# A recommendation tower on one core: pairwise projections as plain fp32 matmuls of 64 contraction rows in two row tiles, in place of hi/lo pairs of 128

## The chip, the cores and the metric

One core of a Trainium2 chip runs the whole program. The metric is the device time of one execution in microseconds (us), from the first instruction to the last; lower is better.

## The reference

For each of 2048 samples, 32 embedding rows of 64 numbers are gathered, one from each of 32 tables. Every pair of fields i < j (496 pairs) has its own 64 x 64 matrix; the pair's score is the bilinear form of the two embeddings. The 496 scores and 16 dense features go through three dense layers.

```python
e = jnp.stack([tbl_0[ids[:, 0]], ..., tbl_31[ids[:, 31]]], axis=1)   # (2048, 32, 64)
p = e[:, ids_x, :]                                # first field of each of the 496 pairs
q = e[:, ids_y, :]                                # second field
pw = jnp.einsum('bpi,pij->bpj', p, w)             # w: (496, 64, 64)
z = jnp.einsum('bpj,bpj->bp', pw, q)
h = jnp.concatenate([z, dense_ctx], axis=1)       # (2048, 512)
h = jnp.maximum(h @ W_top1 + b_top1, 0.0)         # 512 -> 512
h = jnp.maximum(h @ W_top2 + b_top2, 0.0)         # 512 -> 256
y = h @ W_top3                                    # 256 -> 1
```

All numbers are fp32.

## The kernel before

The batch is cut into 4 tiles (`TILES`) of 512 samples (`TB`). Samples lie along the free dimension, embedding elements along the partitions. Two neighbouring fields make a "twin": field 2m in partitions 0 to 63, field 2m+1 in 64 to 127. The stages of one tile:

- **Gather** (GpSimd, L340 to L351). For each of 16 turns k, 8 indirect DMAs bring the rows of twin m = 15 - k for 512 samples into a ring of 8 buffers `rows`. The ids of the tile are loaded by GpSimd first (L336).
- **Turn** (`turn`, L603). Four transposes (L607) put the twin into the PSUM bank `desk_ps`; ScalarE copies it to `vT` (L453).
- **Split of the embeddings** (ScalarE L464, L468, L480; VectorE L560, L563). Each source field i gets a hi part (rounded to the format fp32r) and a lo part (the rest), and each stands twice, in both halves of the partitions of `mov`.
- **Split of the weights** (ScalarE L435 to L444, VectorE L550). In tile 0, `w_ring` gets the hi part of each matrix in partitions 0 to 63 and the lo part in 64 to 127, group by group (8 chunks each, 30 groups). SyncE stores each group in DRAM (`w_split`, L367) and loads it again into a ring of 8 in tiles 1 to 3 (L374).
- **Project** (`project`, L622). A chunk is one source field against one twin, 128 output columns. It takes two fp32r matmuls of 128 contraction rows and 512 columns (L646), accumulated in one PSUM bank: weights hi|lo times source hi, then times source lo. Two chunks make a unit (124 a tile); the units rotate over three PSUM buffers `proj` of two banks (`PROJ_RING`). Eight chunks a tile are "odd": the pairs inside a twin, four matmuls each.
- **Multiply** (VectorE, L574, L581). `prod` = `proj` times the target twin, a unit of 128x1024 in one or two instructions, into a ring of 8. A unit of `project` waits for the multiply of the unit three before.
- **Reduce** (`reduce`, L650). A step is two units: four fp32 matmuls (L657) of 128 rows, 32 output columns and 512 moving columns, with 0/1 weights `sel`, each to its own 32 partitions of `z_ps`. Each adds the partitions of two pairs into two rows of the bank. 62 steps a tile in four banks' worth (`z_copy`, L498).
- **Tower** (`tower`, L662). Seven items a tile: six of four full fp32 matmuls (L678, L685), one small (L690). Items of tile t run within tile t+1; those of the last tile are the tail.

The order on every engine comes from one list, `tile_schedule` (L111): tile 0 has its own list, with the weight split (P, Q, K) among the work; tiles 1 to 3 run one body in a loop (`over_tiles`, L316), in which waits are on a register's value. On TensorE the steady pattern is two steps of project units (16 matmuls), then two reduces (8 matmuls), with a turn or a tower item among the projections now and then. A turn of the next tile starts when the body begins again.

Of the kernel before, what the change touches and what calls it, by code (L numbers as in the profile page):

```python
# [8 lines left out]
P = 128  # L29
# [4 lines left out]
SOURCES = FIELDS - 1  # L34


def pair_row(i, j):

    return i * (2 * FIELDS - i - 1) // 2 + j - i - 1


def chunk_order():


    chunks = []
# [12 lines left out]
ZBANKS = 4
TWIN_CHUNKS = [c for c in CHUNKS if c[0] == "twin"]
ODD = FIELDS // 4  # L60
LAG = 2
WG = 8
WGROUPS = len(TWIN_CHUNKS) // WG
SPLITS = WGROUPS // 2
WCOLS = WG * P
MLP = H1 // P + H2 // P + 1


def chunk_pairs(chunk):

    kind, i, m = chunk
    if kind == "twin":
        return [(i, 2 * m), (i, 2 * m + 1)]
    return [(4 * m, 4 * m + 1), (4 * m + 2, 4 * m + 3)]


def z_row(c, half):

    bank, step, group = c // (STEP * SLOTS), c % (STEP * SLOTS) // STEP, c % STEP
    return bank * P + 32 * group + 2 * step + half  # L80


def dense_row(d):

    return (ZBANKS - 1) * P + 32 * (d // 4) + 28 + d % 4


GATHER_RING, MOV_RING, W_RING, RAW_RING, PROJ_RING, PROD_RING = 8, 8, 8, 2, 3, 8
KEEP_FROM = 1
EARLY_FIRST, EARLY = 6, 4  # L90
LATER_FIRST, LATER = 2, 1
W_AHEAD = 6


def with_lo_halves(events, first):


    early, later = (EARLY_FIRST, LATER_FIRST) if first else (EARLY, LATER)
    out, due = [], []
    for ev in events:  # L100
        out.append(ev)
        if ev[0] == "T":
            due.append((ev[1], later if ev[1] >= early else 0))
        elif ev[0] in "AB":
            due = [(k, left - 1) for k, left in due]
        out += [("L", k) for k, left in due if left <= 0]
        due = [(k, left) for k, left in due if left > 0]
    return out


def tile_schedule(first):  # L111

    group_end = {}
    seen = 0
    for c, chunk in enumerate(CHUNKS):
        if chunk[0] == "twin":
            seen += 1
            if seen % WG == 0:
                group_end[seen // WG - 1] = c // STEP  # L130

    def first_step(k):

        return min(c for c, (_, i, _) in enumerate(CHUNKS) if i <= FIELDS - 1 - 2 * k) // STEP

    def arrives(k):

        return 2.9 * (k + 1) + 2.7

    if first:  # L140
        ev = [("P", 0), ("T", 0), ("P", 1), ("Q", 0), ("T", 1), ("K", 0), ("Q", 1), ("K", 1), ("P", 2), ("T", 2),
              ("Q", 2), ("K", 2)]
# [621 lines left out]
```

## Time and profile before

| | |
|---|---|
| median of 3 runs | 922.78 us (922.12 to 925.37) |
| span of the profiled execution | 921.2 us |
| TensorE busy (matmul) | 857.1 us, 93% |
| VectorE busy | 707.6 us, 77% |
| ScalarE busy | 375.2 us, 41% |
| GpSimd busy | 505.2 us, 55% |
| moved by DMA | 90.99 MB, mean 99 GB/s |

The profiled execution has no time of its own beside its span; the span lies 1.6 us below the median of the runs. Busy time is the union of an engine's records. Matmuls overlap in the array, so the mean duration of one is longer than the distance from one to the next, and distances between starts are the better price. An fp32 matmul leaves two MATMUL records and two LDWEIGHTS records, an fp32r matmul or a transpose one of each: the 992 reduce matmuls are x1984 in the profile, the 1920 fp32r matmuls of the twin chunks x1920.

### The profile page before, as it was taken

To read this page: it belongs to the slowest core of one execution; us is meant where nothing else is said; L and a number is where in the kernel's file an instruction comes from. 1 tells how busy PE (TensorE), PEld (TensorE's weight loads), DVE (VectorE), ACT (ScalarE), POOL (GpSimd) and SP (SyncE) were. 2 spreads that over 40 slices of the span, in tenths; PEclk is the share of its full clock that TensorE was granted. 3 is DMA by queue.
4 is the path that set the end of the run, shared out by engine and by line. 5 is a ranking of instruction groups with operands and counts; after the bars stand their busy time and mean duration, and the time that the engine had idled before them with its cause. 6 is when DMAs were issued, how large, how long until landed. Compare 5 with 4: busy or idle time off the path is not lost.

```text
span 921.2 us, 13633 instructions
## 1 busy us (share of the span) xinstructions
PE 857.1 (93%) x4544; PEld 494.4 (54%) x4544; DVE 707.6 (77%) x752; ACT 375.2 (41%) x571; POOL 505.2 (55%) x522
## 2 busy tenths in 40 slices
PE   0257999899999999999999999999999999999998
PEld 0135555555555555655545655556555565555553
DVE  2357899888856888888857888888867788888860
ACT  2645676544057443222248432421228434242202
POOL 5777777677777776763337775773327772000000
PEclk9978999999999999999999999999999999999999
DMA  3451555345431543331331433432221433222000
GB/s 87 117 189 45 164 162 154 103 160 185 120 94 27 165 117 96 115 114 58 88 97 27 143 118 112 110 107 78 80 100 24 132 106 101 92 92 69 1 1 1
DMA packets 37058, 90.99 MB, mean 99 GB/s; under 512 B 10992, under 2 KB 11008, under 8 KB 36864
## 3 DMA queue, kind: packets, MB, share of 16 engines
q1 hardware_dynamic: 19600, 70.93, 22.8%
q0 software_dynamic: 16512, 17.07, 9.1%
q10 hardware_dynamic: 880, 2.10, 0.7%
q8 instruction: 43, 0.70, 0.3%
q14 instruction: 23, 0.19, 0.1%
HBM read 74.32 MB, written 15.74 MB: 98 GB/s over the span
## 4 chain that ended last, share of the span: by engine, by line
PE 85%; POOL 6%; issue 4%; DVE 3%; ACT 2%; DMA 1%; DVEq 0%; ACTq 0%; POOLq 0%
PE proj L646 51%; PE z_ps L657 24%; POOL rows L347 6%; PE desk_ps L607 3%; PE proj L678 3%; PE desk_ps L678 2%; PE desk_ps L685 2%; DVE mov L560 1%; DVE prod L581 1%; DMA ids_sb<-ids 1%; DVE prod L574 1%; ACT mov L464 0%; PE proj L685 0%; ACT h_sb L491 0%; ACT vT L453 0%
## 5 line engine op out<-in xcount | busy, mean ns | idle before, releaser
L347 POOL DMA_INDIRECT rows<-tbl,ids_sb x512 | 502.1, 981 | 252.1 <-issue 172.8
L574 DVE TENSOR_TENSOR prod<-proj,vT 128x1024 f32<-128x1024 f32 x416 | 485.7, 1215 | 89.5 <-PE proj L646 87.9
L646 PE MATMUL proj<-mov,w_ring 128*128 128x512 f32 x1920 | 506.4, 409 | 6.6 <-DVE prod L574 3.9
L646 PEld LDWEIGHTS proj<-mov,w_ring 128*128 128x128 f32 x1920 | 352.0, 191 | 179.5 <-issue 67.9
L657 PE MATMUL z_ps<-prod,sel 128*32 128x512 f32 x1984 | 239.2, 599 | 0.4 <-DVE prod L581 0.4
L453 ACT ACTIVATE vT<-desk_ps 128x512 f32<-128x512 f32 x64 | 38.2, 596 | 390.9 <-PE desk_ps L607 307.7
L560 DVE TENSOR_TENSOR mov<-vT,mov 64x512 fp32r<-64x512 f32 x124 | 85.6, 690 | 59.7 <-ACT mov L464 50.3
L657 PEld LDWEIGHTS z_ps<-prod,sel 128*32 128x32 f32 x1984 | 51.5, 109 | 119.5 <-issue 84.7
L581 DVE TENSOR_TENSOR prod<-proj,vT 128x512 f32<-128x512 f32 x128 | 83.1, 682 | 17.4 <-PE proj L646 16.8
L607 PE MATMUL desk_ps<-ident,rows 128*128 128x128 f32 x256 | 42.1, 290 | 53.7 <-DMA rows<-tbl,ids_sb 51.9
L464 ACT ACTIVATE mov<-vT 64x512 fp32r<-64x512 f32 x124 | 78.1, 629 | 7.2
L468 ACT ACTIVATE mov<-mov 64x512 fp32r<-64x512 f32 x124 | 78.0, 629 | 3.5
L607 PEld LDWEIGHTS desk_ps<-ident,rows 128*128 128x128 f32 x256 | 32.3, 147 | 69.8 <-DMA rows<-tbl,ids_sb 35.3
L480 ACT ACTIVATE mov<-mov 64x512 fp32r<-64x512 f32 x92 | 58.0, 630 | 10.0 <-DVE mov L560 7.3
L646 PE MATMUL proj<-mov,w_odd_sb 128*128 128x512 f32 x128 | 37.3, 414 | 0.0
L646 PEld LDWEIGHTS proj<-mov,w_odd_sb 128*128 128x128 f32 x128 | 24.4, 193 | 10.0 <-issue 4.8
L441 ACT ACTIVATE w_ring<-w_ring 64x1024 fp32r<-64x1024 f32 x15 | 15.8, 1055 | 33.1 <-DVE w_ring L550 30.8
L678 PE MATMUL proj<-z_sb,w_sb 128*128 128x512 f32 x64 | 29.0, 594 | 0.3 <-ACT z_sb L506 0.3
L678 PE MATMUL desk_ps<-z_sb,w_sb 128*128 128x512 f32 x64 | 29.0, 596 | 0.0
L581 DVE TENSOR_TENSOR prod<-proj,v_odd 128x512 f32<-128x512 f32 x32 | 21.9, 684 | 6.2 <-PE proj L646 6.0
L685 PE MATMUL desk_ps<-h_sb,w_sb 128*128 128x512 f32 x56 | 25.6, 599 | 0.0
L550 DVE TENSOR_TENSOR w_ring<-w_raw,w_ring 128x1024 fp32r<-128x1024 f32 x15 | 18.2, 1215 | 6.8 <-ACT w_ring L435 6.7
(32 smaller groups left out, 179.3 us busy)
## 6 DMA issues: line engine op xcount, KB each, us to landing
w_ring<-w_split SPq DMA_DIRECT2D x90, 512.0 KB, 3.3
w_split<-w_ring SPq DMA_DIRECT2D x30, 512.0 KB, 5.9
rows<-tbl,ids_sb POOLq DMA_INDIRECT x512
w_raw<-w_twin SPq DMA_DIRECT2D x15, 512.0 KB, 4.2
w_sb<-w ACTq DMA_DIRECT2D x1, 1024.0 KB
w_odd_raw<-w_odd ACTq DMA_DIRECT2D x2, 256.0 KB, 5.7
w_sb<-w ACTq DMA_DIRECT2D x1, 512.0 KB
ids_sb<-ids POOLq DMA_DIRECT2D x4, 64.0 KB, 2.2
```

The source lines that it names most:

```text
L347: pool.indirect_dma_start(rows[:, k % GATHER_RING, blk, half * EMBED:(half + 1) * EMBED], None, tables[field], bass.IndirectOffsetOnAxis(a ...
L464: last = act.activation(mov[own(i), mov_slot(i), 0, :], vT[own(i), m, :], ACT.Copy)
L468: act.activation(mov[other(i), mov_slot(i), 0, :], mov[own(i), mov_slot(i), 0, :].bitcast(fp32), ACT.Copy).then_inc(s_src_hi, 1)
L480: act.activation(mov[other(i), mov_slot(i), 1, :], mov[own(i), mov_slot(i), 1, :].bitcast(fp32), ACT.Copy).then_inc(s_src_lo, 1)
L560: dve.tensor_tensor(mov[own(i), mov_slot(i), 1, :], vT[own(i), m, :], mov[own(i), mov_slot(i), 0, :].bitcast(fp32), ALU.subtract).then_inc ...
L574: dve.tensor_tensor(prod[:, u % PROD_RING, :, :], proj[u % PROJ_RING][:, :, :], vT[:, a[2]:b[2] + 1:b[2] - a[2], :], ALU.mult).then_inc(s_ ...
L581: last = dve.tensor_tensor(prod[:, u % PROD_RING, n, :], proj[u % PROJ_RING][:, n, :], target, ALU.mult)
L607: last = pe.transpose(desk_ps[:, blk * P:(blk + 1) * P], rows[:, k % GATHER_RING, blk, :], ident[:, :])
L646: last = pe.matmul(proj[u % PROJ_RING][:, n, :], lhsT=wt, rhs=mov[:, mov_slot(src), part, :], start=(x == 0), stop=(x == len(passes) - 1))
L657: last = pe.matmul(z_ps[32 * q:32 * q + 32, :], lhsT=sel[:, slot, :], rhs=prod[:, (2 * t + q // 2) % PROD_RING, q % 2, :], start=(slot == ...
L678: last = pe.matmul(mlp_ps, lhsT=w1_sb[:, G, n * P:(n + 1) * P], rhs=z_sb[:, G, :], start=(G == 0), stop=(G == ZBANKS - 1))
L685: last = pe.matmul(mlp_ps, lhsT=w2_sb[:, G, c * P:(c + 1) * P], rhs=h1_sb[:, G, :], start=(G == 0), stop=(G == H1 // P - 1))
```

## The change

The program becomes one flat list of events over all tiles, and the projections change their form:

- A twin unit is now both fields of a source twin a against one target twin m: two plain fp32 matmuls of 64 contraction rows, 128 output columns and 512 moving columns. The first uses partitions 0 to 63 of the weights and of `vT`, the second 64 to 127, each to its own PSUM bank. There are 120 twin units a tile. Four "lone" units a tile hold the 16 pairs inside the twins: four fp32 matmuls each of 64 rows and 64 output columns, in two row tiles. 124 units a tile, as before.
- Nothing is split in hi and lo; `mov`, `w_ring`, `w_split` and all that fills them go. All weights (120 x 64 KB) are loaded once, in five pieces, by SyncE.
- VectorE has only the multiplies: one 128x1024 instruction a unit, the target twin read twice.
- SyncE loads the ids of tile 0 ahead of everything, and those of the others once; GpSimd has only the gathers. The ring of 8 `rows` is refilled without a pause between tiles.
- `z_sb` has two buffers; `sel` is a window on one small strip.
- Order: a visit is four units, then a turn or a tower item if one is due, then two reduces of the visit before. The first four turns of a tile lie in the last four visits of the tile before. In tile 0, turns stand just ahead of the units that need them.

```diff
+def schedule():
+    out = []
+    turn_visit = {k: (PHASE[TWINS - 1 - k] - 6) // VISIT for k in range(EARLY, TWINS)}
+    free = [v for v in range(3, VISITS - EARLY) if v not in turn_visit.values()]
+    for t in range(TILES):
+        for u in range(UNITS):
+            if t == 0:
+                for k in range(TWINS):
+                    at = PHASE[TWINS - 1 - k] if k else 0
+                    if u == (at if k <= 5 else at - 2):
+                        out.append(("T", 0, k))
+            out.append(("U", t, u))
+            if u % VISIT < VISIT - 1:
+                continue
+            v = u // VISIT
+            if t:
+                out += [("T", t, k) for k in range(EARLY, TWINS) if turn_visit[k] == v]
+                out += [("M", t - 1, n) for n in range(MLP) if free[n] == v]
+            if t < TILES - 1 and v >= VISITS - EARLY:
+                out.append(("T", t + 1, v - (VISITS - EARLY)))
+            for n in (2 * v - 2, 2 * v - 1):
+                if n >= 0:
+                    out.append(("R", t, n))
+                elif t:
+                    out.append(("R", t - 1, QUADS + n))
...
+            sp.dma_start(ids_sb[:, 0, :], ids[:, 0, :]).then_inc(s_ids[0], 16)
+            sp.wait_ge(s_ids[0], 16)
...
+                sp.dma_start(w_sb[:, lo:hi, :], w_twin[:, lo:hi, :]).then_inc(s_w[g], 16)
...
-            def turned(tile, k):
-                for i in mine:
-                    last = act.activation(mov[own(i), mov_slot(i), 0, :], vT[own(i), m, :], ACT.Copy)
...
-            def weights_lo(j):
-
-                dve.wait_ge(s_whi, j + 1)
-                dve.tensor_tensor(w_ring[:, (2 * j + 1) % W_RING, :], w_raw[:, j % RAW_RING, :],
-                                  w_ring[:, 2 * j % W_RING, :].bitcast(fp32), ALU.subtract).then_inc(s_wlo, 1)
...
+                if kind == "twin":
+                    target = vT[:, m:m + 1, :].to_broadcast([P, 2, TB])
+                else:
+                    dve.wait_ge(s_vlone, t * LONES + LONES - a)
+                    target = v_lone[:, :, :]
+                dve.tensor_tensor(prod[:, U % PROD_RING, :, :], proj[U % PROJ_RING][:, :, :],
+                                  target, ALU.mult).then_inc(s_prod, 1)
...
+            def project(t, u):
+                kind, a, m = UNIT_LIST[u]
+                U = t * UNITS + u
+                wait(pe, s_prod, U - PROJ_RING + 1)
+                into = proj[U % PROJ_RING]
+                if kind == "twin":
+                    if m == TWINS - 1:
+                        pe.wait_ge(s_vt, t * TWINS + TWINS - a)
+                        if t == 0:
+                            pe.wait_ge(s_w[W_GROUP[a]], 16)
+                    x = w_at(a, m)
+                    pe.matmul(into[:, 0, :], lhsT=w_sb[0:EMBED, x, :], rhs=vT[0:EMBED, a, :], start=True, stop=True)
+                    pe.matmul(into[:, 1, :], lhsT=w_sb[EMBED:P, x, :], rhs=vT[EMBED:P, a, :],
+                              start=True, stop=True).then_inc(s_proj, 1)
+                    return
...
-                    passes = [(wt, src, part) for wt, src in parts for part in range(2)]
-                    for x, (wt, src, part) in enumerate(passes):
-                        last = pe.matmul(proj[u % PROJ_RING][:, n, :], lhsT=wt, rhs=mov[:, mov_slot(src), part, :],
-                                         start=(x == 0), stop=(x == len(passes) - 1))
+                    b = 4 * a + 2 * n
+                    pe.matmul(into[EMBED:P, n, :], lhsT=w_lone_sb[0:EMBED, a, n, :], rhs=vT[0:EMBED, b, :],
+                              start=True, stop=True)
+                    last = pe.matmul(into[0:EMBED, n, :], lhsT=w_lone_sb[EMBED:P, a, n, :],
+                                     rhs=vT[EMBED:P, b + 1, :], start=True, stop=True)
                 last.then_inc(s_proj, 1)
```

The order on TensorE late in tile 0, before: 16 fp32r matmuls (`proj<-mov,w_ring`), 8 reduce matmuls (`z_ps`), and a turn (`desk_ps<-ident,rows`) with projections on both sides of it.

```order
L646 MATMUL proj<-mov,w_ring 128x512 x16
L657 MATMUL z_ps<-prod,sel 32x512 x8
L646 MATMUL proj<-mov,w_ring 128x512 x4
L607 MATMUL desk_ps<-ident,rows 128x128 x4
L646 MATMUL proj<-mov,w_ring 128x512 x12
L657 MATMUL z_ps<-prod,sel 32x512 x8
```

The same engine after, early in tile 1: L354 and L355 are the two row tiles of a unit, four units stand between reduces (L375), and the turn (L339) stands between the last unit and the reduces.

```order
L354 MATMUL proj<-vT,w_sb 128x512
L355 MATMUL proj<-vT,w_sb 128x512
L354 MATMUL proj<-vT,w_sb 128x512
L355 MATMUL proj<-vT,w_sb 128x512
L354 MATMUL proj<-vT,w_sb 128x512
L355 MATMUL proj<-vT,w_sb 128x512
L354 MATMUL proj<-vT,w_sb 128x512
L355 MATMUL proj<-vT,w_sb 128x512
L339 MATMUL desk_ps<-ident,rows 128x128 x4
L375 MATMUL z_ps<-prod,sel 32x512 x8
```

So 16 matmuls between reduces have become 8, and turns and tower items no longer have projections on both sides.

VectorE in tile 0, before: multiplies (`prod`) with the splits of weights (`w_ring`, L550) and of embeddings (`mov`, L560) between them.

```order
L574 TENSOR_TENSOR prod<-proj,vT 128x1024 x4
L550 TENSOR_TENSOR w_ring<-w_raw,w_ring 128x1024
L574 TENSOR_TENSOR prod<-proj,vT 128x1024 x4
L560 TENSOR_TENSOR mov<-vT,mov 64x512 x2
L574 TENSOR_TENSOR prod<-proj,vT 128x1024 x2
L581 TENSOR_TENSOR prod<-proj,vT 128x512 x2
```

And after, the first rows behind its memsets:

```order
L324 TENSOR_TENSOR prod<-proj,vT 128x1024 x6
L324 TENSOR_TENSOR prod<-proj,v_lone 128x1024
L324 TENSOR_TENSOR prod<-proj,vT 128x1024 x22
L324 TENSOR_TENSOR prod<-proj,v_lone 128x1024
```

Only multiplies are left on VectorE, one for each unit.

## Rows read from the trace of the kernel before

**Rows 1.** Chain of work that ended last: shares of the span by line

```profile
PE proj L646 51%; PE z_ps L657 24%; POOL rows L347 6%; PE desk_ps L607 3%; PE proj L678 3%; PE desk_ps L678 2%; PE desk_ps L685 2%; DVE mov L560 1%; DVE prod L581 1%; DMA ids_sb<-ids 1%; DVE prod L574 1%; ACT mov L464 0%; PE proj L685 0%; ACT h_sb L491 0%; ACT vT L453 0%
```

**Rows 2.** Busy time by stretch, tile 1: stretch, length, engines, clock, DMA share, GB/s

```profile
259.10:471.10 212.00, 211.27 (x1137) 121.62 (x1135) 171.51 (x183) 82.21 (x132) 127.02 (x131) 1.00 0.33 96
```

**Rows 3.** TensorE in order of time, tile 1: start, length, line, records

```profile
402.75 1.92 PE L657 MATMUL z_ps<-prod,sel 128*32 128x512 f32 x16
404.60 3.96 PE L646 MATMUL proj<-mov,w_ring 128*128 128x512 f32 x16
408.49 1.92 PE L657 MATMUL z_ps<-prod,sel 128*32 128x512 f32 x16
410.35 1.90 PE L646 MATMUL proj<-mov,w_ring 128*128 128x512 f32 x7
```

**Rows 4.** The same, cut off at 405.2 us

```profile
404.60 0.98 PE L646 MATMUL proj<-mov,w_ring 128*128 128x512 f32 x3
```

**Rows 5.** Weight loads of the reduces at 402.75 us, in order of time

```profile
402.74 0.16 PEld L657 LDWEIGHTS z_ps<-prod,sel 128*32 128x32 f32 x8 [0.35 <-DVE prod L574]
403.20 0.13 PEld L657 LDWEIGHTS z_ps<-prod,sel 128*32 128x32 f32 x4 [0.30 <-issue]
403.63 0.13 PEld L657 LDWEIGHTS z_ps<-prod,sel 128*32 128x32 f32 x4 [0.30 <-issue]
```

**Rows 6.** The tail in order of time, TensorE and its weight loads

```profile
894.11 1.06 PE L657 MATMUL z_ps<-prod,sel 128*32 128x512 f32 x8
...
895.56 1.07 PE L657 MATMUL z_ps<-prod,sel 128*32 128x512 f32 x8 [0.39 <-DVE prod L581]
...
900.10 3.60 PE L678 MATMUL proj<-z_sb,w_sb 128*128 128x512 f32 x8
900.10 0.19 PEld L678 LDWEIGHTS proj<-z_sb,w_sb 128*128 128x128 f32 x1 [0.24 <-issue]
...
903.53 3.60 PE L678 MATMUL desk_ps<-z_sb,w_sb 128*128 128x512 f32 x8
```

**Rows 7.** TensorE in order of time around a turn, tile 3

```profile
839.45 3.06 PE L646 MATMUL proj<-mov,w_ring 128*128 128x512 f32 x12
842.35 0.60 PE L607 MATMUL desk_ps<-ident,rows 128*128 128x128 f32 x4
...
843.81 1.93 PE L657 MATMUL z_ps<-prod,sel 128*32 128x512 f32 x16
```

**Rows 8.** VectorE in order of time, tile 1

```profile
403.70 6.87 DVE L574 TENSOR_TENSOR prod<-proj,vT 128x1024 f32<-128x1024 f32 x6
```

**Rows 9.** Chain of work in order of time: its piece on the ids

```profile
1.43 6.29 DMA ids_sb<-ids
```

**Rows 10.** Tile 0 in order of time: first gathers, turns 6 and 7

```profile
7.99 0.99 POOL L347 DMA_INDIRECT rows<-tbl,ids_sb  x1 [5.10 <-DMA ids_sb<-ids]
...
9.28 0.94 POOL L347 DMA_INDIRECT rows<-tbl,ids_sb  x1 [0.30 <-issue]
...
81.72 1.11 PE L607 MATMUL desk_ps<-ident,rows 128*128 128x128 f32 x4 [4.23 <-DMA rows<-tbl,ids_sb]
...
92.63 0.65 PE L607 MATMUL desk_ps<-ident,rows 128*128 128x128 f32 x4
```

**Rows 11.** Tile 0 in order of time around 180 us

```profile
179.45 1.23 DVE L550 TENSOR_TENSOR w_ring<-w_raw,w_ring 128x1024 fp32r<-128x1024 f32 x1 [1.78 <-ACT w_ring L435]
...
181.86 3.39 PE L646 MATMUL proj<-mov,w_ring 128*128 128x512 f32 x8 [2.34 <-DVE prod L574]
```

**Rows 12.** DMA issues: count, KB each, median us to landing

```profile
w_ring<-w_split SPq DMA_DIRECT2D x90, 512.0 KB, 3.3
w_split<-w_ring SPq DMA_DIRECT2D x30, 512.0 KB, 5.9
...
ids_sb<-ids POOLq DMA_DIRECT2D x4, 64.0 KB, 2.2
```

More of the change, by code:

```diff
@@ L60, with unit_order @@
[L60 to L65, printed above, removed]
-MLP = H1 // P + H2 // P + 1
-def chunk_pairs(chunk):
-    kind, i, m = chunk
+def unit_order():
+    units = []
+    for a in range(TWINS - 1, -1, -1):
+        units += [("twin", a, m) for m in range(TWINS - 1, a, -1)]
+        if a % 4 == 0:
+            units.append(("lone", a // 4, None))
+    return units
+UNIT_LIST = unit_order()
+UNITS = len(UNIT_LIST)
+QUADS = UNITS // 2
+SLOTS = 16
@@ L483, in tower, with turned @@
-            def tower(tile, n, banks):
-                mlp_ps = banks[n]
-                wait(act, s_tower, tile, MLP, n + 1 - MLP)
+            def turned(t, k):
+                m = TWINS - 1 - k
+                act.wait_ge(s_turn, t * TWINS + k + 1)
+                if t:
+                    mine = max(n for n, (kind, a, x) in enumerate(UNIT_LIST)
+                               if kind == "twin" and m in (a, x) or kind == "lone" and m // 4 == a)
+                    act.wait_ge(s_prod, (t - 1) * UNITS + mine + 1)
+                act.activation(vT[:, m, :], desk_ps[:, :], ACT.Copy).then_inc(s_vt, 1)
+                if m % 4 == 0:
+                    h = m // 4
+                    before = t * UNITS + UNIT_LIST.index(("lone", (h + 1) % LONES, None))
+                    if h == LONES - 1:
+                        before -= UNITS
+                    wait(act, s_prod, before + 1)
+                    act.wait_ge(s_vt, t * TWINS + k + 1)
+                    for n in range(2):
+                        b = m + 2 * n
+                        act.activation(v_lone[EMBED:P, n, :], vT[EMBED:P, b, :], ACT.Copy)
+                        last = act.activation(v_lone[0:EMBED, n, :], vT[0:EMBED, b + 1, :], ACT.Copy)
+                    last.then_inc(s_vlone, 1)
@@ L597, in _ @@
+            for kind, t, n in EVENTS:
+                if kind == "U":
+                    multiply(t, n)
         @block.tensor
@@ L662, in tower @@
-            def tower(tile, n, banks):
-                mlp_ps = banks[n]
-                tail = banks is tail_desks
-                if tail:
-                    wait(pe, s_act, tile, MLP, n + (n == MLP - 1) - MLP)
-                elif n == 0 or n >= 3:
-                    wait(pe, s_act, tile, MLP, n + 1 - MLP)
+                    wait(pe, s_z, t * ZBANKS + bank)
+                for q in range(4):
+                    U = t * UNITS + 2 * n + q // 2
+                    last = pe.matmul(z_ps[32 * q:32 * q + 32, :], lhsT=sel[:, 30 - 2 * slot:62 - 2 * slot],
+                                     rhs=prod[:, U % PROD_RING, q % 2, :],
+                                     start=(slot == 0), stop=(slot == SLOTS - 1 or n == QUADS - 1))
```

577 lines of the change are left out of this document (158 added, 419 removed).

## The prediction

> **What bounds the kernel now.** I read the chain of waits first: the projections (51%), the reduces (24%), the turns and the tower, all on TensorE, make most of it [rows 1]. The busy times by stretch say the same of one tile in the loop: 211.3 of 212.0 us for TensorE, 171.5 for VectorE, at a granted clock of 1.00 [rows 2]. So a tile of the loop costs what TensorE's instructions cost, and the question is the price of each kind. That comes from starts in order of time. Two steps repeat every 5.74 us: 16 projection records take 3.89 us and two reduces 1.85 us [rows 3]. Inside a block of projections a record costs (1.90 - 0.98) / 4 = 0.23 us [rows 3, 4], so 16 of them are 3.68 us and going in and out of the block costs 0.21. The reduces show something else that matters here. Eight fp32 matmuls leave 16 records, and their weight loads come in bursts: eight at 402.74, four at 403.20, four at 403.63, the next block at 404.60 [rows 5]. That is four pass pairs of some 0.43 us in which four matmuls run side by side in different columns of the array, and 1.85 - 4 x 0.43 = 0.14 us for the change of form. A full fp32 matmul, alone in the array, takes (903.53 - 900.10) / 4 = 0.858 us, two pass pairs of 0.429 [rows 6].
>
> Tile 0 is different: until turn 7 TensorE waits for gathers (at 81.72 for 4.23 us), and from 92.63 on it has a backlog [rows 10].
>
> **The change, part by part.**
>
> *Projection of a unit.* Removed: four fp32r matmuls, 4 x 0.23 = 0.92 us. Added: two fp32 matmuls in two row tiles. No row shows two row tiles at once. Bounds: 0.858 us, if they run fully side by side (no row has one fp32 matmul of 512 columns that is faster than that, so it can't be less), and 1.716 us, if they run one after the other. I take 0.858, from the row that it is nearest to: the reduces, also fp32, also 512 columns, also parts of the array, overlap four times with nothing lost but the 0.14 us of the block [rows 5]. Going in and out of a block of four units costs between 0.14 (reduces) and 0.21 us (projections before); I take 0.17. A visit of four units and two reduces is then 4 x 0.858 + 0.17 + 1.85 = 5.45 us against 5.74. A lone unit has two matmuls after each other in each row tile, 1.716 us.
>
> *Turns.* With its neighbours of the same form a turn costs 843.81 - 839.45 - 3.89 = 0.47 us now [rows 3, 7]. It will stand between two other forms, so one more change: +0.14, 0.61 us. For the 8 turns inside the projections of tile 0 it is two changes. Tower items get one more change each, 7 x 0.14 = 1.0 us a tile. Bounds for a change: 0 and 0.28.
>
> *A tile of the loop, before*, by this method: 512 records x 0.23 = 117.8; 31 blocks x 0.21 = 6.5; 31 x 1.85 = 57.5; 16 turns x 0.47 = 7.5; tower 6 x 3.43 + 0.6 = 21.1; sum 210.4, with 1.6 us of waits left to the 212.0 measured. *After*: 120 x 0.858 = 103.0; 4 x 1.716 = 6.9; 31 x 0.17 = 5.3; 57.5; 16 x 0.61 = 9.8; tower 22.1; sum 204.6. So only 7.4 us a tile, 3.5%.
>
> *VectorE.* Six 128x1024 multiplies in 6.87 us, of which the last runs 1.2, are 1.13 us each [rows 8]. 124 x 1.13 = 140 us a tile in place of 171.5, under 204.6. Reading the same twin twice moves as many elements, so I cost it at nothing. Within a visit VectorE needs 4 x 1.13 = 4.5 of 5.45 us. Three buffers let TensorE run ahead: the fourth unit of a visit needs the multiply of the first, which ends at some 0.858 + 0.16 + 1.2 = 2.3 us, and starts at 2.6. That is covered by 0.3 us; if a multiply came later, this start is what moves.
>
> *Splits.* The embedding splits lie on VectorE and ScalarE, beside TensorE, and are worth nothing in the loop. In tile 0 the weight splits do hold TensorE: a multiply waits behind the split at 179.45, and TensorE stands for 2.34 us [rows 11]. From turn 7 to the start of tile 1 (92.63 to 259.10, 166.5 us) the same prices as above give some 152 us; the rest is such waits, and it goes.
>
> *Weights and DMA.* 90 loads and 30 stores of 512 KB go [rows 12]; the chain holds none of them [rows 1], so they cover nothing up and their going is worth nothing. In their place 7.9 MB are loaded at the start, beside the gathers. The first piece (1 MB) is needed at turn 1, the second at turn 6. Landings may be late by a few us in the first 45 us, but what paces the turns is the issue, 0.94 + 0.30 = 1.24 us a gather [rows 10], 10 us a turn.
>
> *Start.* The ids took 6.29 us beside other loads, and the gathers began at 7.99 [rows 9, 10]; the median landing of such a load is 2.2 us [rows 12]. Alone, ahead of the weights, I expect the first gather at 4, so turn 7 at 88.6 (bounds: no gain, 4 us).
>
> *Gathers later.* 128 x 1.24 = 159 us a tile, under 204.6, and now without a pause for ids. Tile 1's turn 4 has its rows at some 4 + 160 + 50 = 214 us and is due at 246. No stall.
>
> *Tile 0 from turn 7:* 101 twin units x 0.858 = 86.7; 3 lone 5.1; 26 visits x (1.85 + 0.17) = 52.6; 13 turns x 0.61 = 7.9 and 8 x 0.14 = 1.1; sum 153.4. Tile 1 starts at 88.6 + 153.4 = 242.0 (259.1 before). Three tiles: 3 x 204.6 less the four turns that no tile follows, 2.4: 611.4, so the last two reduces begin at 853.4 (894.1 before). The tail was 921.2 - 894.1 = 27.1; the 0.4 us wait for a multiply in it goes [rows 6]: 26.7. **Span 880.1 us** against 921.2: 17 us from tile 0, 24 from the loop (the four turns among them). The median of the runs lies 1.6 above the span: 881.7, say 882.
>
> **The rivals.**
>
> *One row tile a pass pair behind the other (slower).* If TensorE starts matmuls strictly in program order and can't pass one that waits for its row tile, then low and high passes of the first matmul run before the second one starts: still two pass pairs a unit in the middle of a block, but one more at its end. Price 0.43 x 124 blocks = +53 us: 880 + 53 + 1.6 = 935 us, 1.3% slower. It decides from 0.33 us a block on. For it: the program puts each matmul whole behind the last. Against: it does so with the four of a reduce too, and they would then take four or five pass pairs and not two [rows 5].
>
> *No overlap at all (slower).* 480 x 0.858 + 16 x 1.716 = +439 us: about 1321 us. Against: again the reduces; for: only columns were seen to overlap, and two row tiles add into two banks at once.
>
> *Weight loads not hidden.* If a row tile's next load had to wait for its running matmul, each pass pair would be 0.19 us longer [rows 6], 0.38 a unit, 496 x 0.38 = +188: 1070 us. The row is against it: the load at 900.10 starts with the matmul that has just begun in all rows, and four matmuls keep their 3.43 us. The Trainium skill, page TensorE: Matmul & The Clock Gate (Part 3: Packing small matmuls — row/col tiling), says that a weight load overlaps a running matmul only in other row groups; by that rule the time is this rival's, and this trace disagrees. The same section measured four row tiles at 3.07 times one, not 4; an estimate from that page is 1.12 us a unit, +128 us, and no run here shows it.
>
> *Another engine takes over the pace.* If VectorE's margin of 0.3 us is not there and visits stay at 5.74 us, 124 x 0.29 = +36: 918 us, hardly faster than now. For it: VectorE is 83% busy in a visit. Against: it has 0.9 us a visit to catch up, and each turn adds.
>
> **How the numbers follow.** Forecast 78%; VectorE's pace 4%; staggered 6%; no overlap 8%; loads not hidden 4%. Its own range: below, 0.03 x 124 = 4 us for blocks and 64 x 0.14 = 9 for changes that cost nothing, 868; above, 4 us for blocks, 9 for dearer changes, 4 for a start that isn't earlier, and up to 31 if a pass pair with 128-column loads carries the excess that an fp32r record has over half a pass pair (0.23 - 0.2145, twice, times 992), though not all at once: 913. The range over all takes in VectorE's pace and the stagger: 866 to 938. A measurement of this kernel can tell 0.5% (4.6 us) from no change. Faster by over 0.5%: 0.78; within: 0.04; slower: 0.18.
>
> **What would show it.** In the loop of the new profile: weight loads of the projections in pairs (two row tiles) every 0.43 us, visits 5.45 us apart, VectorE at 140 us a tile; tile 1 starting near 242 us and the last reduces near 853; the first gather near 4 us. I am wrong if the two row tiles start 0.43 us apart or more, if a visit is over 5.74 us, or if TensorE waits for multiplies in every visit.

## The result and the profile after

| | before | after |
|---|---|---|
| median | 923.07 us (922.12 to 925.37, 4 runs) | **886.74 us** (885.79 to 888.95, 4 runs) |
| ratio | | 0.9605 (0.9587 to 0.9624) |
| span of the profiled execution | 921.2 us | 885.8 us |

The change saves 36 us, 4.0%; the forecast was 882 us, and its range of 866 to 938 holds the result. Four parts of the span can be set against the forecast. TensorE's turn 7 is at 84.34 us (before 92.63 [rows 10], forecast 88.6). Tile 1 starts at 238.87 (before 259.10, forecast 242.0). The loop, from there to the start of the last two reduces, takes 616.0 us (before 635.0, forecast 611.4). The tail takes 31.0 us (before 27.1, forecast 26.7). The loop of before holds 48 turns and that of after 44, since four turns of tile 1 (0.59 us each) now lie in tile 0; the forecast had this too.

The page of the profile after: busy time of the engines, the chain of waits by line, and the groups of the two row tiles and of the multiply.

```profile
PE 837.1 (95%) x4544; PEld 300.2 (34%) x4544; DVE 574.6 (65%) x499; ACT 113.9 (13%) x185; POOL 484.3 (55%) x518
...
PE proj L354 48%; PE z_ps L375 25%; PE desk_ps L388 6%; POOL rows L201 6%; PE desk_ps L339 4%; PE proj L362 3%; PE desk_ps L395 3%; PE proj L388 1%; PE proj L355 1%; PE proj L395 0%; DMA rows<-tbl,ids_sb 0%; ACT z_sb L291 0%; PE desk_ps L401 0%; DMA ids_sb<-ids 0%; ACT h_sb L277 0%
...
L324 DVE TENSOR_TENSOR prod<-proj,vT 128x1024 f32<-128x1024 f32 x480 | 555.6, 1216 | 266.8 <-PE proj L355 266.6
...
L354 PE MATMUL proj<-vT,w_sb 64*128 64x512 f32 x960 | 454.7, 611 | 3.6 <-issue 2.2
L355 PE MATMUL proj<-vT,w_sb 64*128 64x512 f32 x960 | 454.8, 611 | 0.0
```

TensorE is still the bound, now at 95% and with no VectorE step in its chain (in [rows 1] three such steps had 1% each). L354 and L355, the two row tiles, are each busy for 455 us, yet TensorE's whole busy time is 837: they lie over each other. L355 never waited by itself. ScalarE and VectorE have lost their splits.

The loop's price list, TensorE in order of time: one visit, a turn, and tower item 0.

```profile
400.80 1.92 PE L375 MATMUL z_ps<-prod,sel 128*32 128x512 f32 x16
402.66 0.69 PE L354 MATMUL proj<-vT,w_sb 64*128 64x512 f32 x1
402.66 0.69 PE L355 MATMUL proj<-vT,w_sb 64*128 64x512 f32 x1
403.19 0.59 PE L354 MATMUL proj<-vT,w_sb 64*128 64x512 f32 x1
403.20 0.59 PE L355 MATMUL proj<-vT,w_sb 64*128 64x512 f32 x1
403.62 0.59 PE L354 MATMUL proj<-vT,w_sb 64*128 64x512 f32 x1
...
405.34 0.59 PE L354 MATMUL proj<-vT,w_sb 64*128 64x512 f32 x1
...
405.76 0.59 PE L354 MATMUL proj<-vT,w_sb 64*128 64x512 f32 x1
...
406.29 1.92 PE L375 MATMUL z_ps<-prod,sel 128*32 128x512 f32 x16
...
411.78 0.66 PE L339 MATMUL desk_ps<-ident,rows 128*128 128x128 f32 x4
412.37 1.49 PE L375 MATMUL z_ps<-prod,sel 128*32 128x512 f32 x12
...
468.08 3.70 PE L388 MATMUL desk_ps<-z_sb,w_sb 128*128 128x512 f32 x8
471.72 1.49 PE L375 MATMUL z_ps<-prod,sel 128*32 128x512 f32 x12
```

The two row tiles start at most 0.01 us apart, and pass pairs follow each other in 0.43 us, so a unit costs 0.858 us. The first pair of a block takes 0.53 (402.66 to 403.19) and so does the last, up to the reduces (405.76 to 406.29): 0.10 for going in and 0.10 for going out. A block is 3.63 us, a visit 5.49 (5.74 before [rows 3]), a turn 0.59, tower item 0 3.64.

Weight loads of that block, in order of time; the last bracket is the wait for the unit three before.

```profile
402.65 0.18 PEld L354 LDWEIGHTS proj<-vT,w_sb 64*128 64x128 f32 x1 [0.84 <-DVE prod L324]
402.66 0.18 PEld L355 LDWEIGHTS proj<-vT,w_sb 64*128 64x128 f32 x1
...
403.62 0.19 PEld L354 LDWEIGHTS proj<-vT,w_sb 64*128 64x128 f32 x1 [0.24 <-issue]
...
405.11 0.18 PEld L354 LDWEIGHTS proj<-vT,w_sb 64*128 64x128 f32 x1 [0.44 <-DVE prod L324]
```

At 403.62 a load starts together with a pass of its own row tile and costs nothing: the next pass starts on its beat at 404.05. The load of the fourth unit (405.11) waits for VectorE's multiply of the first unit, but its matmul still starts on time at 405.34. VectorE in order of time at this place; the first of the three is that multiply.

```profile
403.83 3.48 DVE L324 TENSOR_TENSOR prod<-proj,vT 128x1024 f32<-128x1024 f32 x3 [0.87 <-PE proj L355]
```

Busy time by stretch: tile 1 of the loop (columns as in [rows 2]), then three stretches of the tail.

```profile
238.87:445.02 206.15, 206.15 (x1141) 74.07 (x1137) 143.39 (x124) 28.16 (x47) 139.57 (x148) 1.00 0.13 25
...
856.60:859.40 2.80, 0.15 (x4) 0.00 (x0) 0.00 (x0) 2.35 (x4) 0.00 (x0) 1.00 0.00 0
859.40:862.00 2.60, 2.55 (x3) 1.15 (x4) 0.00 (x0) 0.00 (x0) 0.00 (x0) 0.52 0.00 0
862.00:864.00 2.00, 2.00 (x5) 0.91 (x4) 0.00 (x0) 0.00 (x0) 0.00 (x0) 0.78 0.00 0
```

In the loop TensorE has no idle time left (211.27 of 212.00 before [rows 2]). In the tail something new stands: 2.7 us in which only ScalarE works, and then a granted clock of 0.52 and 0.78. The same place in order of time, TensorE:

```profile
853.11 3.64 PE L375 MATMUL z_ps<-prod,sel 128*32 128x512 f32 x32
859.45 5.37 PE L388 MATMUL desk_ps<-z_sb,w_sb 128*128 128x512 f32 x8 [2.71 <-ACT z_sb L291]
864.66 3.60 PE L388 MATMUL proj<-z_sb,w_sb 128*128 128x512 f32 x8
```

TensorE waits 2.71 us for the copies of `z`, and the first tower item takes 5.21 us where the later ones take 3.43 [rows 6]. The x32 record holds four reduces; the last two begin 1.72 us into it, at 854.83, which is where the 31.0 us of the tail are counted from.

The start, in order of time:

```profile
0.75 0.42 SPq L209 DMA_DIRECT2D ids_sb<-ids  x1
...
2.95 1.10 POOL L201 DMA_INDIRECT rows<-tbl,ids_sb  x1 [1.48 <-DMA ids_sb<-ids]
```

The first gather stands at 2.95 us, not at 7.99 [rows 10], since the ids are now loaded first and alone.

### The profile page after: what moved, and what is told of

Its sections match the earlier page's. It is cut to its first block, busy times and chain, and to the rows that moved or that the text cites. A ratio compares the mean times of both kernels' runs of the same rounds, so it can differ in the third digit from the quotient of the medians.

```text
span 885.8 us, 11091 instructions
## 1 busy us (share of the span) xinstructions
PE 837.1 (95%) x4544; PEld 300.2 (34%) x4544; DVE 574.6 (65%) x499; ACT 113.9 (13%) x185; POOL 484.3 (55%) x518
## 4 chain that ended last, share of the span: by engine, by line
PE 91%; POOL 6%; issue 2%; DMA 0%; ACT 0%
PE proj L354 48%; PE z_ps L375 25%; PE desk_ps L388 6%; POOL rows L201 6%; PE desk_ps L339 4%; PE proj L362 3%; PE desk_ps L395 3%; PE proj L388 1%; PE proj L355 1%; PE proj L395 0%; DMA rows<-tbl,ids_sb 0%; ACT z_sb L291 0%; PE desk_ps L401 0%; DMA ids_sb<-ids 0%; ACT h_sb L277 0%
## 5 line engine op out<-in xcount | busy, mean ns | idle before, releaser
L324 DVE TENSOR_TENSOR prod<-proj,vT 128x1024 f32<-128x1024 f32 x480 | 555.6, 1216 | 266.8 <-PE proj L355 266.6
L201 POOL DMA_INDIRECT rows<-tbl,ids_sb x512 | 483.6, 945 | 225.0 <-issue 152.1
L354 PE MATMUL proj<-vT,w_sb 64*128 64x512 f32 x960 | 454.7, 611 | 3.6 <-issue 2.2
L355 PE MATMUL proj<-vT,w_sb 64*128 64x512 f32 x960 | 454.8, 611 | 0.0
L354 PEld LDWEIGHTS proj<-vT,w_sb 64*128 64x128 f32 x960 | 169.6, 188 | 274.1 <-issue 139.6
L375 PE MATMUL z_ps<-prod,sel 128*32 128x512 f32 x1984 | 239.6, 601 | 0.0
L355 PEld LDWEIGHTS proj<-vT,w_sb 64*128 64x128 f32 x960 | 169.6, 188 | 0.0
L375 PEld LDWEIGHTS z_ps<-prod,sel 128*32 128x32 f32 x1984 | 52.3, 109 | 139.0 <-issue 90.7
L339 PE MATMUL desk_ps<-ident,rows 128*128 128x128 f32 x256 | 44.0, 297 | 39.2 <-DMA rows<-tbl,ids_sb 39.1
L339 PEld LDWEIGHTS desk_ps<-ident,rows 128*128 128x128 f32 x256 | 28.3, 146 | 88.8 <-issue 88.8
L388 PE MATMUL desk_ps<-z_sb,w_sb 128*128 128x512 f32 x112 | 53.4, 620 | 2.7 <-ACT z_sb L291 2.7
L388 PEld LDWEIGHTS desk_ps<-z_sb,w_sb 128*128 128x128 f32 x112 | 20.8, 195 | 34.3 <-issue 34.3
L362 PE MATMUL proj<-vT,w_lone_sb 64*64 64x512 f32 x64 | 30.8, 602 | 0.0
L364 PE MATMUL proj<-vT,w_lone_sb 64*64 64x512 f32 x64 | 30.8, 602 | 0.0
L324 DVE TENSOR_TENSOR prod<-proj,v_lone 128x1024 f32<-128x1024 f32 x16 | 19.6, 1224 | 12.2 <-PE proj L364 11.8
L266 ACT ACTIVATE v_lone<-vT 64x512 f32<-64x512 f32 x32 | 20.1, 627 | 1.6
L267 ACT ACTIVATE v_lone<-vT 64x512 f32<-64x512 f32 x32 | 20.1, 630 | 0.4
L395 PEld LDWEIGHTS desk_ps<-h_sb,w_sb 128*128 128x128 f32 x56 | 10.1, 189 | 15.1 <-issue 15.1
```

The lines of the kernel that those rows point to most:

```text
L201: pool.indirect_dma_start(rows[:, k % GATHER_RING, blk, half * EMBED:(half + 1) * EMBED], None, tables[field], bass.IndirectOffsetOnAxis(a ...
L266: act.activation(v_lone[EMBED:P, n, :], vT[EMBED:P, b, :], ACT.Copy)
L324: dve.tensor_tensor(prod[:, U % PROD_RING, :, :], proj[U % PROJ_RING][:, :, :], target, ALU.mult).then_inc(s_prod, 1)
L339: last = pe.transpose(desk_ps[:, blk * P:(blk + 1) * P], rows[:, k % GATHER_RING, blk, :], ident[:, :])
L354: pe.matmul(into[:, 0, :], lhsT=w_sb[0:EMBED, x, :], rhs=vT[0:EMBED, a, :], start=True, stop=True)
L355: pe.matmul(into[:, 1, :], lhsT=w_sb[EMBED:P, x, :], rhs=vT[EMBED:P, a, :], start=True, stop=True).then_inc(s_proj, 1)
```

## The experiments

Five questions were open: whether the tail is what it looks like; whether the two row tiles really overlap for the whole gain; what a change of form costs; how thin VectorE's margin is; and how much of the gain has nothing to do with the form of the projections. Ratios are to the kernel before, each run beside it on its own chip. It had medians of 923.07 to 923.68 us there, so differences to the changed kernel, which was measured beside the first of these, can be off by some 0.6 us.

**The tail (version a1, from the changed kernel).** The tower's wait for the last copy of `z` goes back to the fourth matmul of item 0, as the kernel before had it.

```diff
                 if n == 0:
                     pe.wait_ge(s_par, 80)
-                    pe.wait_ge(s_z, (t + 1) * ZBANKS)
-                    pe.wait_ge(s_dense[t % 2], (t // 2 + 1) * 64)
+                    pe.wait_ge(s_z, (t + 1) * ZBANKS - 1)
                 if n < H1 // P:
                     for G in range(ZBANKS):
+                        if n == 0 and G == ZBANKS - 1:
+                            pe.wait_ge(s_z, (t + 1) * ZBANKS)
+                            pe.wait_ge(s_dense[t % 2], (t // 2 + 1) * 64)
```

> The changed kernel, but the first tower item waits for the last z copy (and the dense rows) only ahead of its fourth matmul and not ahead of its first. Theory: in the tail TensorE stands 2.7 us for that copy and then runs its next matmuls at 0.86 us a record in place of 0.43 until the clock is back, so both go: the first item starts at some 856.8 and takes 3.4 us, span 885.8 - 4.4 = 881.4, time 882.3 (-0.5%). Rival: the slow matmuls have nothing to do with the idle time (a fixed event); then only the wait goes, 2.7 us or less: 884.

Measured: 883.28 us (883.19 to 883.49), ratio 0.9562 (0.9549 to 0.9575), span 881.6. TensorE in order of time:

```profile
853.35 3.64 PE L375 MATMUL z_ps<-prod,sel 128*32 128x512 f32 x32
856.92 3.71 PE L390 MATMUL desk_ps<-z_sb,w_sb 128*128 128x512 f32 x8
860.46 3.60 PE L390 MATMUL proj<-z_sb,w_sb 128*128 128x512 f32 x8
```

The median lies between the 882.3 of the theory and the 884 of the rival, and the trace decides. Item 0 follows the reduces without a gap and takes 3.54 us; by stretch the granted clock is 1.00 throughout, so the slow matmuls were no fixed event. Tail: 881.6 - (853.35 + 1.72) = 26.5 us, against 26.7 in the forecast. The wait and the lower clock behind it were the whole miss of the tail. This version is faster than both kernels.

**Overlap of the two row tiles (a2).** Both matmuls of a unit in the first row tile.

```diff
-                    pe.matmul(into[:, 1, :], lhsT=w_sb[EMBED:P, x, :], rhs=vT[EMBED:P, a, :],
+                    pe.matmul(into[:, 1, :], lhsT=w_sb[0:EMBED, x, :], rhs=vT[0:EMBED, a, :],
```

> The changed kernel with both matmuls of a twin unit in the first row tile (the second takes the weights and embeddings of partitions 0 to 63 too, so half the scores are wrong); number, shapes, banks, order and waits stay. Theory (the two row tiles run side by side, and this is worth 0.858 us a unit): 460 units behind turn 7 x 0.858 = +395, up to 480 x 0.858 = +412: 1270 to 1300 us, and pass pairs of the two matmuls 0.43 us apart and not together. Rival (a matmul of 64 rows is cheaper than one of 128, and the overlap is not what pays): under 1100 us.

Measured: 1292.57 us (one run). TensorE in order of time:

```profile
606.15 1.12 PE L354 MATMUL proj<-vT,w_sb 64*128 64x512 f32 x2
607.11 1.02 PE L355 MATMUL proj<-vT,w_sb 64*128 64x512 f32 x2
...
613.21 0.66 PE L339 MATMUL desk_ps<-ident,rows 128*128 128x128 f32 x4
```

A block takes 613.21 - 606.15 = 7.06 us: 16 passes of 0.429 and the same 0.20. So each row tile's pass costs a full 0.429 us, one after the other, and the second row tile saves exactly half: 0.858 us a unit. Where this overlap is lost, the time is 406 us above the changed kernel, and 369 us above the kernel before, where the change saved 36. That also shows that loads into a row tile with a running matmul are free, since here all loads are of that kind.

**Price of a change of form (a3).** Twice as many blocks, each half as long.

```diff
-VISIT = 4
+VISIT = 2
...
-            for n in (2 * v - 2, 2 * v - 1):
+            for n in (v - 1,):
```

> The changed kernel with visits of two units and one reduce step (VISIT = 2) in place of four and two: twice as many changes between projections and reduces, all else the same. Theory (a change of form costs 0.20 us around a block of projections and 0.14 around a block of reduces, in each of 124 more pairs of blocks): visits of 2.91 us, +0.34 x 124 = +42 us, 928. Rival (these 0.20 and 0.14 us are not the change of form but VectorE's lateness at the end of a run of four units): shorter runs give VectorE more room, +0 to +10 us.

Measured: 929.23 us (929.19 to 929.29), 42.5 more than the changed kernel. TensorE in order of time:

```profile
401.55 1.07 PE L375 MATMUL z_ps<-prod,sel 128*32 128x512 f32 x8
402.55 0.69 PE L354 MATMUL proj<-vT,w_sb 64*128 64x512 f32 x1
...
404.46 1.06 PE L375 MATMUL z_ps<-prod,sel 128*32 128x512 f32 x8
```

Two units cost 1.91 us (4 x 0.429 + 0.20) and one reduce 1.00 (2 x 0.429 + 0.14). So a pair of blocks costs 0.34 us beside its work, and 124 more of them 42 us: the price of the forms is per change, whatever stands between. The Trainium skill, page TensorEngine Tiling (Array Packing), section Key Properties, says that a change of tiling mode drains TensorE; the rows agree, at 0.34 us for a change and its way back.

**Projections in the form of before (a4).** The changed program, with its flat order, its start and its resident weights, but each bank again by two fp32r matmuls of 128 rows.

```diff
-                    pe.matmul(into[:, 0, :], lhsT=w_sb[0:EMBED, x, :], rhs=vT[0:EMBED, a, :], start=True, stop=True)
-                    pe.matmul(into[:, 1, :], lhsT=w_sb[EMBED:P, x, :], rhs=vT[EMBED:P, a, :],
-                              start=True, stop=True).then_inc(s_proj, 1)
+                    for n in range(2):
+                        for part in range(2):
+                            last = pe.matmul(into[:, n, :], lhsT=w_r[:, :], rhs=vT[:, a, :],
+                                             start=(part == 0), stop=(part == 1))
+                    last.then_inc(s_proj, 1)
```

> The changed kernel with the projections of the twin units in the form of the kernel before: four fp32r matmuls of 128 contraction rows (all with the first unit's matrix, rounded once, and with both fields of the twin in the contraction, so the scores are not the reference's); lone units, order, gathers and VectorE as changed. Theory (the form of the projections is worth 0.06 to 0.07 us a unit and the rest of the gain is the start and the stalls of tile 0): a visit takes 5.7 us in place of 5.49, turns 0.5 in place of 0.59; 124 x 0.25 - 60 x 0.1 less what the wait for gathers in tile 0 hides = +20 to +28 us, 907 to 915. Rival (the gain is the flat program and the gathers): within 5 us of 887.

Measured: 902.67 us (900.99 to 902.86), ratio 0.9766 (0.9751 to 0.9781), span 901.0. TensorE in order of time:

```profile
242.28 1.43 PE L361 MATMUL proj<-vT,w_r 128*128 128x512 f32 x5
...
403.02 3.96 PE L361 MATMUL proj<-vT,w_r 128*128 128x512 f32 x16
406.91 1.93 PE L382 MATMUL z_ps<-prod,sel 128*32 128x512 f32 x16
408.77 3.92 PE L361 MATMUL proj<-vT,w_r 128*128 128x512 f32 x16
412.62 0.64 PE L382 MATMUL z_ps<-prod,sel 128*32 128x512 f32 x4
```

The new form itself is worth 15.9 us, just under half of the gain, and less than was expected: it saves 0.22 to 0.26 us a block (3.89 and 3.85 here, 3.63 there), but turns (0.59 us, 0.53 here) and tower items (3.63, 3.52 here) are dearer beside it. The other 20 us belong to the program around the projections, which has no splits in this run either.

**VectorE's margin (a6, a8, a9).** The forecast gave 0.3 us between the end of the first multiply of a visit and the fourth unit that needs its buffer. First, two multiplies of 512 columns a unit in place of one of 1024:

```diff
-                dve.tensor_tensor(prod[:, U % PROD_RING, :, :], proj[U % PROJ_RING][:, :, :],
-                                  target, ALU.mult).then_inc(s_prod, 1)
+                for n in range(2):
+                    half = vT[:, m, :] if kind == "twin" else v_lone[:, n, :]
+                    last = dve.tensor_tensor(prod[:, U % PROD_RING, n, :], proj[U % PROJ_RING][:, n, :],
+                                             half, ALU.mult)
+                last.then_inc(s_prod, 1)
```

> The changed kernel with each multiply of 128x1024 made as two of 128x512 (1.29 us a unit in place of 1.13). VectorE would still be under its time a visit (5.2 of 5.5 us). Theory (the fourth unit of a visit starts as soon as the multiply of the first is done, with no more than 0.05 us to spare): TensorE loses 0.1 us a visit, +10 to +14 us, 897 to 901. Rival (VectorE is off the path): within 2 us of 887. Third way: VectorE becomes the bound and visits take 5.7 us or more: 910 and up.

Measured: 887.72 us (887.60 to 887.83), 1 us from the changed kernel. My theory fell: the load of the fourth unit came 2.52 us after the start of its block, against 2.45 in the changed kernel, so the split multiply ended only 0.07 us later, and the matmul was on time. It had not stressed the margin. So the first multiply was made late by a known amount, a memset of 256 columns ahead of it (a8), then of 512 (a9):

```diff
+                if u % VISIT == 0:
+                    dve.memset(junk[:, 0:256], 0.0)
```

> The changed kernel with a memset of 128x256 (some 0.25 us) on VectorE ahead of the multiply of the first unit of each visit, which is the one that the fourth unit waits for. The split multiply made it 0.07 us later and cost nothing, so the margin is over 0.07. Theory (the margin is the 0.16 us between the weight load and the matmul in that run, or less): TensorE loses 0.1 to 0.2 us a visit, +12 to +25 us, 899 to 912. Rival (visits have more room than that, since only the load has to come in time): under +3 us.

> The same with a memset of 128x512 (some 0.5 us, the reading of it in the kernel before was 0.485). VectorE is then at some 5.0 of 5.5 us a visit, still not the bound by its time. Theory: 0.25 us a visit more than the run with 128x256, +40 to +55 us against the changed kernel, 927 to 942. Rival (a margin of 0.4 us or more): under +15 us.

Measured: 897.51 us (895.11 to 898.32) and 924.59 us (922.86 to 927.39), 10.8 and 37.9 more than the changed kernel, each just below its expected range. The version a8 in order of time, TensorE:

```profile
402.19 0.69 PE L357 MATMUL proj<-vT,w_sb 64*128 64x512 f32 x1
...
404.87 0.68 PE L357 MATMUL proj<-vT,w_sb 64*128 64x512 f32 x1
...
405.39 0.59 PE L357 MATMUL proj<-vT,w_sb 64*128 64x512 f32 x1
```

and weight loads and VectorE at the same place:

```profile
404.86 0.18 PEld L357 LDWEIGHTS proj<-vT,w_sb 64*128 64x128 f32 x1 [0.65 <-DVE prod L327]
```

```profile
403.45 0.27 DVE L326 MEMSET junk<- 128x256 f32 x1 [1.43 <-PE proj L358]
```

The load comes 2.67 us after the start of the block, just when its matmul is due, so the first pass pair takes 0.52 us in place of 0.43: the load is no longer ahead. That costs 0.09 us a visit, 11 us in all. The version a9 in order of time, TensorE:

```profile
399.20 0.69 PE L357 MATMUL proj<-vT,w_sb 64*128 64x512 f32 x1
...
402.13 0.69 PE L357 MATMUL proj<-vT,w_sb 64*128 64x512 f32 x1
...
403.19 1.06 PE L378 MATMUL z_ps<-prod,sel 128*32 128x512 f32 x8
```

Its fourth unit starts 402.13 - 399.20 = 2.93 us after the block, together with its load, 0.26 past due, and with the same 0.09 that makes the 0.35 us by which this block is longer (3.99 against 3.63). In the changed kernel the load stands at 405.11 - 402.66 = 2.45. It can come 0.07 us later at no cost (a6) and not 0.22 later (a8); a straight line through the losses of a8 (0.09 at 2.67) and a9 (0.35 at 2.93) reaches nothing at 2.58. **So the margin is, by this estimate, 0.13 us and not 0.3.** Beyond it, 0.1 us of lateness in each visit costs some 10 us (27.1 us for the 0.26 us between a8 and a9).

**What is not the form of the projections (b1, b2, from the kernel before).** The first ids alone and ahead of every other load:

```diff
+            sp.dma_start(ids_sb[:, :], ids[0, :, :]).then_inc(s_ids0, 16)
+            sp.wait_ge(s_ids0, 16)
...
+            act.wait_ge(s_ids0, 16)
             for half in range(2):
                 act.dma_start(w_odd_raw[half * EMBED:(half + 1) * EMBED, :, :, :], w_odd).then_inc(s_oraw, 16)
```

> The kernel before with one part of the change: SyncE loads the ids of tile 0 ahead of everything, and all other loads wait for them. Theory (the turns of tile 0 are paced by the gathers until turn 7, so an earlier first gather moves all behind it): the first gather at 3 in place of 8 us, turn 7 at 87 to 89, time -3 to -5 us, 919. Rival (tile 0 is bound by its splits, too, so the start is swallowed later): 0 to -1 us.

Measured: 918.75 us (918.54 to 919.80), ratio 0.9949 (0.9934 to 0.9963): 4.9 us. The first gather is at 3.14 us, turn 7 at 88.3:

```profile
88.29 0.66 PE L616 MATMUL desk_ps<-ident,rows 128*128 128x128 f32 x4 [0.93 <-DMA rows<-tbl,ids_sb]
```

The split of the weights away from VectorE, to ScalarE:

```diff
                 act.activation(w_ring[:, even % W_RING, :], w_raw[:, j % RAW_RING, :], ACT.Copy).then_inc(s_whi, 1)
+                act.activation(w_ring[:, odd % W_RING, :], w_raw[:, j % RAW_RING, :], ACT.Copy).then_inc(s_wlo, 1)
...
-                    if ev[0] == "P":
-                        weights_lo(ev[1])
-                    elif ev[0] == "L":
+                    if ev[0] == "L":
```

> The kernel before without the weight split on VectorE in tile 0: ScalarE writes the rounded weights into the place of the lo parts too (so the lo parts are wrong), 15 VectorE instructions of 1.2 us gone, 15 of 1.06 us more on ScalarE. Theory (TensorE's waits in tile 0 behind turn 7, some 12 us against the same work in the changed kernel, come from multiplies that are late behind the split): 7 to 12 us less, 911 to 916. Rival (they come from ScalarE or from the changes of form): 0 to -3 us.

Measured: 917.82 us (917.00 to 918.80), ratio 0.9939 (0.9921 to 0.9958): 5.8 us, less than expected. TensorE in order of time:

```profile
91.94 0.60 PE L606 MATMUL desk_ps<-ident,rows 128*128 128x128 f32 x4
...
252.89 0.60 PE L606 MATMUL desk_ps<-ident,rows 128*128 128x128 f32 x4
```

From turn 7 to tile 1 it takes 161.0 us against 166.5. So VectorE's splits of weights held TensorE for 5.5 us. That is nearly all the waiting there was. In this stretch the kernel before has 435 fp32r records, 27 pairs of reduces and nine turns, by the forecast's prices 435 x 0.23 + 27 x (1.85 + 0.21) + 9 x 0.47 = 159.9 us. So 6.6 of the 166.5 were waits, and 1.1 stay in b2. (The forecast had "some 152 us" for it: that is 428 records and 26 pairs of reduces, without a turn.) ScalarE's splits were not taken away alone.

## Where the gain comes from

By spans, from 921.2 over 901.0 (a4) to 885.8 (each difference is rounded by itself):

| step | us | shown by |
|---|---|---|
| earlier first gather: turn 7 from 92.6 to 88.3 | 4.3 | b1, alone (4.9 by medians) |
| rest of the way to turn 7 (88.3 to 84.5) | 3.7 | a4; steadier gathers, see below |
| turn 7 to tile 1 (166.5 to 157.7) | 8.7 | a4; VectorE's splits alone 5.5 by b2 |
| loop, program around the projections (635.0 to 627.7) | 7.3 | a4 |
| tail, new wait | -3.9 | a4; undone in a1 |
| **program around the projections** | **20.2** | a4 against before |
| form, tile 0 (242.3 to 238.9) | 3.4 | after against a4 |
| form, loop (627.7 to 616.0) | 11.8 | after against a4 |
| **form of the projections** | **15.2** | after against a4 |

The rows of tile 0 and of the loop do not compare the same work. In a4 four turns of tile 1 (0.53 us each, 2.1 in all) have gone from the loop to tile 0, so at equal work the loop gives 5.2 and not 7.3 us, and tile 0 gives 2.1 us more. Turn 7 also stands one pair of reduces later in the order of a4.

What steadier gathers means: the 64 gathers of the first 80 us have a mean of 946 ns; before, 63 in the like stretch had 999. With 64 before turn 7 that is 3.4 us. The trace of before shows what slowed them, here GpSimd and VectorE in order of time:

```profile
48.47 1.22 DVE L550 TENSOR_TENSOR w_ring<-w_raw,w_ring 128x1024 fp32r<-128x1024 f32 x1
48.95 1.55 POOL L347 DMA_INDIRECT rows<-tbl,ids_sb  x1 [0.30 <-issue]
50.81 0.94 POOL L347 DMA_INDIRECT rows<-tbl,ids_sb  x1 [0.30 <-issue]
```

A gather takes longer when VectorE makes a split beside it. Of the 512 gathers of before, 143 overlap such an instruction; their mean is 1.07 us and the longest takes 1.67. The other 369, beside multiplies or beside nothing, have a mean of 0.94 and none takes over 0.99, though the loads and stores of weights go on around them. After, where no split is left, the mean is 0.94. In the first 80 us the DMA moves even more after than before (132 against 102 GB/s), so its traffic is not the cause. That the splits are the cause is read from these overlaps; the runs without a split, a4 and the changed kernel, differ from before in more than that.

Nor can the 20.2 us all be had without the new form. The hi/lo form needs its splits; a4 leaves them out, and its scores are wrong. In a kernel with right scores only the early ids were shown alone (b1). Keeping the weights in SBUF and the flat order were not tried alone.

## Why the prediction was right, and where it was off

| term | forecast | measured |
|---|---|---|
| pair of row tiles, a unit | 0.858 | 0.858 |
| in and out of a block | 0.17 | 0.20 |
| visit | 5.45 | 5.49 |
| lone unit | 1.716 | 1.864 |
| turn | 0.61 | 0.59 |
| tile of the loop | 204.6 | 206.15 |
| VectorE, a tile | 140 | 143.4 |
| first gather | 4 | 2.95 |
| turn 7 | 88.6 | 84.34 |
| turn 7 to tile 1 | 153.4 | 154.5 |
| VectorE's margin | 0.3 | 0.13 (estimate) |
| tail | 26.7 | 31.0 |

- **The unit was priced exactly**, and it was the bet: no row of before had two row tiles at once. Reading it off the reduces [rows 5] held: a pass pair takes 0.43 us with four column tiles there and with two row tiles here. The rivals "no overlap" and "one row tile a pass pair behind" fall by the rows after (starts at most 0.01 us apart) and by a2.
- **Weight loads.** The rival "not hidden" falls. The sentence of the Trainium skill behind it (page TensorE: Matmul & The Clock Gate, Part 3: Packing small matmuls — row/col tiling), that a load overlaps a matmul only when the row group differs, disagrees with this trace: at 403.62 a load and a matmul of one row tile start together and the next pass starts on its beat. The measurement decides. The mechanism told in the same section is wider and fits these rows: there a load may also be pulled ahead of a running matmul if it goes to the background weight buffer. The same section has 3.07 times for four row tiles. Two row tiles here give (7.06 - 0.20) / (3.63 - 0.20) = 2.0.
- **The tail was mis-sized, by 4.3 us.** "The tail was 27.1; the wait for a multiply goes: 26.7" took the order of waits in `tower` as unchanged. The rewritten tower puts the wait for all four copies ahead of item 0's first matmul. TensorE idles 2.71 us, and its granted clock is then 0.52, the level of 1.2 GHz. a1 shows both and takes both back.
- **The loop was mis-sized, by 1.5 us a tile**: 31 x 0.03 for blocks; 4 x 0.15 for lone units, whose 64x64 form is again another form beside the twin units and costs its own way in (851.24 after a block of twins, 0.10, then 0.05); 6 x 0.06 for tower items; less 16 x 0.02 for turns. The sum is 0.9 + 0.6 + 0.4 - 0.3 = 1.6.
- **The way to turn 7 was mis-sized, by 4.3 us to the good.** 1 us is the earlier first gather. The rest is the pace: the forecast moved turn 7 by the earlier start and left the way there as it was, 88.6 - 4 = 84.6 us, which is 92.63 - 7.99 of before. It took 84.34 - 2.95 = 81.4, with no split beside a gather any more. The forecast took the splits to be worth something only through the multiplies behind them.
- **Where the forecast put the gain**: 17 us in tile 0 and 24 in the loop. It was 20.2 and 19.0, less 3.9 in the tail. The misses at the start (4.3 us too late) and in the tail (4.3 too short) cancelled, and that was luck; the 5.7 us by which the span was missed are the loop's 4.6 and 1.1 of tile 0 behind turn 7. The price of the waits in tile 0 was off as well (14.5 us for 6.6), but no term of the sum used it.
- **VectorE's margin** was mis-sized without a cost here. The multiply starts 403.83 - 402.66 = 1.17 us into the block, not 0.858 + 0.16 = 1.02; and what has to be in time is the weight load, by the estimate above 0.1 us ahead of the matmul. (The forecast's 2.3 is also a slip: 0.858 + 0.16 + 1.2 is 2.2.) "Another engine takes over the pace" is refuted for this kernel, by some 0.13 us only; a9 shows that rival at 925 us.
- **Two slips in the sums** change nothing: 31 x 1.85 is 57.4 and not 57.5, and the lower end of the forecast's own range, 882 - 4 - 9, is 869 and not 868.

Open: 1.7 us a tile of the loop between before and a4 at equal work (5.2 over three tiles), of which [rows 2] shows only 0.7 as idle time; and what ScalarE's splits cost.

## What to carry to other kernels

Price an operation that the trace doesn't show from its nearest sibling in the same engine (here, column tiles for row tiles), and count beside it every change of form: 0.14 to 0.20 us a block here, which decides how long blocks should be. When a program is rewritten around a change, compare the place of each wait, above all in the tail, where nothing hides it: one wait moved by three matmuls cost 4 of 36 us. And test the part that gets the credit alone: more than half of this gain (20.2 of 35.4 us of span) came from an early ids load, fewer side jobs in tile 0 and fewer waits, not from faster matmuls, though most of the side jobs could only go because the new matmuls need no hi and lo parts.

## What the hardware showed that I had not expected

- After 2.7 us without a matmul in the tail, the granted clock fell to the level of 1.2 GHz (0.52 from 859.40 to 862.00, 0.78 from there to 864.00). That added 1.7 us to the wait's 2.7: an item of 5.21 us in place of 3.54.
- Two row tiles of 64 rows in fp32 run fully side by side, 2.0 times one (0.858 against 1.716 us a unit), though the program puts one whole matmul after the other.
- A weight load that isn't ahead of its matmul costs 0.09 us and not its full 0.19 (a8, 404.86).
- GpSimd's indirect gathers took 1.07 us on the mean, and up to 1.67, beside VectorE's splits, which read and write SBUF only (143 gathers of before), and 0.94 beside its multiplies, which read PSUM, or beside nothing (the other 369).
